# A host-laid attention band, and filler matmuls between dependent matmuls, in a four-stage kernel

**Profiler page.** One profiled execution on the slowest core, in us unless ns is written; L12 is line 12 of the kernel. 1 busy time (PEld: TensorE's weight loads), 2 busy tenths in 40 slices (PEclk: granted clock), 3 DMA queues, 4 the chain that ended last, 5 costly groups with the idle time before them and its releaser, 6 DMA issues. The chain is left out here.

```text
span 216.1 us, 3088 instructions; the slowest of 8 cores (210.7 to 216.1 us)
## 1 busy us (share of the span) xinstructions
PE 184.5 (85%) x1194; PEld 105.3 (49%) x1194; DVE 154.1 (71%) x233; ACT 101.4 (47%) x164; POOL 100.0 (46%) x62
## 2 busy tenths in 40 slices
PE   0897899999999999999989998997565565999994
PEld 0242376655656565657843563444323242554562
DVE  0655779989898895536662228999999999984611
ACT  2001575245866134464311468987746565731320
POOL 1003918999999961011200055068675757630000
PEclk9996999999999999999975899999999999999999
DMA  5980000000000000000003000320000000000001
GB/s 165 261 276 3 3 0 0 5 0 0 5 0 0 3 0 0 3 0 3 0 2 78 22 0 0 85 63 3 0 0 0 0 0 5 0 0 0 0 0 49
DMA packets 2350, 5.57 MB, mean 26 GB/s; under 512 B 416, under 2 KB 928, under 8 KB 2336
## 3 DMA queue, kind: packets, MB, share of 16 engines
q1 hardware_dynamic: 2176, 5.25, 8.6%
q10 hardware_dynamic: 160, 0.13, 0.2%
HBM read 4.33 MB, written 0.26 MB: 21 GB/s over the span
## 5 line engine op out<-in xcount | busy, mean ns | idle before, releaser
L1656 POOL TENSOR_TENSOR hc<-hS,cs 128x1024 f32<-128x1024 f32 (+1 forms) x17 | 35.5, 2096 | 23.0 <-ACT cs L1578 10.5
L664 POOL TENSOR_TENSOR ue<-eT,vT 128x1024 f32<-128x1024 f32 x14 | 39.3, 2845 | 5.5 <-ACT vT L690 5.5
L1646 DVE TENSOR_TENSOR_SCAN hS<-da,PS 128x1024 f32<-128x1024 f32 x16 | 36.6, 2286 | 1.5
L819 PE MATMUL PS<-ue,taps 128*64 128x256 f32 x256 | 31.2, 385 | 0.0
L714 ACT ACTIVATE oTs<-PS 128x1024 f32<-128x1024 f32 x16 | 16.4, 1026 | 29.5 <-PE PS L832 29.5
L1453 PE MATMUL PS<-cst,hc 128*128 128x128 f32 x104 | 14.2, 278 | 15.4 <-POOL hc L1656 15.4
L907 DVE TENSOR_TENSOR on<-PS,rdT 128x1024 f32<-128x1024 f32 x16 | 19.5, 1222 | 8.7 <-PE PS L819 6.9
L1578 ACT ACTIVATE cs<-PS 128x1024 f32<-128x1024 f32 x15 | 15.4, 1024 | 14.4 <-PE PS L1447 14.4
L819 PEld LDWEIGHTS PS<-ue,taps 128*64 128x64 f32 x256 | 16.9, 136 | 9.6 <-issue 2.5
L1453 PEld LDWEIGHTS PS<-cst,hc 128*128 128x128 f32 x104 | 11.2, 140 | 21.4 <-POOL hc L1656 21.4
L896 DVE TENSOR_TENSOR ue<-eT,vT 128x2048 f32<-128x2048 f32 x7 | 20.2, 2887 | 0.0
(11 more groups left out here) (315 smaller groups left out, 300.4 us busy)
## 6 DMA issues: line engine op xcount, KB each, us to landing
x<-in_x SPq DMA_DIRECT2D x4, 512.0 KB, 7.3
cst<-in_consts SPq DMA_DIRECT2D x1, 512.0 KB, 11.3
rope<-in_rope SPq DMA_DIRECT2D x1, 512.0 KB, 4.2
pb<-in_pack_b SPq DMA_DIRECT2D x1, 414.0 KB, 10.5
sel<-in_select SPq DMA_DIRECT2D x1, 288.0 KB, 11.4
stack<-xhi SPq DMA_DIRECT2D x4, 64.0 KB, 2.0
stack<-xmid SPq DMA_DIRECT2D x4, 64.0 KB, 2.0
stack<-xlo SPq DMA_DIRECT2D x4, 64.0 KB, 2.0
```

The costliest lines, as they stand in the source:

```text
L664: G.tensor_tensor(*weighted(s, slice(hh * HH, (hh + 1) * HH)), ALU.mult).then_inc(u_pool, 1)
L819: ins = E.matmul(PS[64 * e:64 * e + 64, BK_CV + 2 * (i % 2) + h // 2, (h % 2) * BD:(h % 2 + 1) * BD], taps[:, hh * HH + h, :, :], ue[:, (2 ...
L1646: V.tensor_tensor_scan(hS[:, n % RING, :], da[:, n % RING, :], banks(b_bank(n)), 0.0, ALU.mult, ALU.add).then_inc(scan_done, 1)
L1656: G.tensor_tensor(hc[:, n % HC_RING, a], hS[:, n % RING, a], cs[:, n % CS_RING, a], ALU.mult).then_inc(hc_done, 1)
```

**Starting point.**

| | before |
|---|---|
| time, three runs | 216.15, 216.86, 217.0 us (median 216.86) |
| profiled execution: its own time | 217.96 us |
| its span, slowest core (core 5) | 216.1 us |
| spans of the eight cores | 210.7 to 216.1 us |
| mean granted TensorE clock of a core | 0.960 to 0.981 |
| busy share on core 5: PE, DVE, ACT, POOL | 85%, 71%, 47%, 46% |
| POOL steps that build `taps`, core 5 | from 19.54 to 27.81 us |

**Task.**

```
x = x + conv_attention(gn(x), ...)   # 3x3 window, 8 heads, softmax over the 9 taps
x = x + whiten_and_gate(gn(x), ...)  # channel covariance over the whole batch, 3 Newton steps, a gate
x = x + mamba(gn(x), ...)            # four groups of 16 channels, 16 states
x = x + rank_conv(gn(x), ...)        # 1x3 and 3x1 convolutions of 8 experts

# in conv_attention
sim_u = unfold(sim, -max) + rel_pos_bias
out   = einsum(softmax(sim_u, 9 taps), unfold(v, 0))
```

**Change tried.** The host now lays the whole band, bias values inside the window and a very negative number outside, as an input `band` of 128 x 512 float32, loaded by one DMA between `pack_a` and `pack_b`. VectorE subtracts the maximum from all of it and ScalarE takes the exponential of all of it; the ten GpSimd steps, the 0/1 band among the constants and `relT` in `pack_a` go. Of the six float32 fillers of 512 columns while `x` loads, the last two go; six of 128 columns come ahead of the first norm's matmul, two behind it, three behind the next, and three ahead of the transposes of the exponentials. In the second stage there are two more bf16 fillers behind the covariance and two in the first Newton step; in the third and fourth one more each in four places, and three more at the end of the third.

```diff
-PACK_A = widths([("vT", DH), ("wk", P), ("qT", HEADS), ("woT", 2 * C), ("rel72", HEADS * WIN),
-                 ("relT", 2 * HEADS * 3)])
+PACK_A = widths([("vT", DH), ("wk", P), ("qT", HEADS), ("woT", 2 * C), ("rel72", HEADS * WIN)])
...
+def lay_band(w):
+
+    rel = w["L0_conv_rel_pos_bias"].reshape(HEADS, 3, 3)
+    p = np.arange(P)
+    r1, w1 = p[:, None, None] // W, p[:, None, None] % W
+    dy, dx = r1 - np.arange(2)[None, :, None], w1 - np.arange(W)[None, None, :] + 1
+    dy, dx = np.broadcast_arrays(dy, dx)
+    inside = (dy >= 0) & (dy <= 2) & (dx >= 0) & (dx <= 2)
+    laid = rel[:, np.clip(dy, 0, 2), np.clip(dx, 0, 2)].transpose(1, 0, 2, 3)
+    return np.ascontiguousarray(np.where(inside[:, None], laid, np.float32(NEG)).reshape(P, HEADS * 2 * W))
...
             eng.dma_start(pa[:, :], inp["pack_a"]).then_inc(load_a, 16)
+            eng.dma_start(taps[:, :, :, :].rearrange("p h r w -> p (h r w)"), inp["band"]).then_inc(load_t, 16)
             eng.dma_start(pb[:, :], inp["pack_b"]).then_inc(load_b, 16)
...
+        def fill(n):
+
+            for _ in range(n):
+                E.matmul(PS[:, 0, 0:P], x[:, 0, 0:P], x[:, 0, 0:P], start=True, stop=True)
+
...
         def gn0_pe(eng):
+            fill(6)
             eng.wait_ge(load_c, 16)
             gn_pe(eng, 0)
+            fill(2)
             eng.wait_ge(load_a, 16)
             eng.wait_ge(qs_ready, 1)
 
             E.matmul(PS[:, 6, 0:HEADS], A["wk"][0:DH, :], qs[:, :], start=True, stop=True).then_inc(simw_ps, 1)
+            fill(3)
...
-            V.tensor_tensor(wrow[:, :, :, :], A["relT"].rearrange("p (r h x) -> p r h x", r=2, x=3),
-                            rmax[:, :].unsqueeze(1).unsqueeze(3).broadcast_to([P, 2, HEADS, 3]),
-                            ALU.subtract).then_inc(taps_in, 1)
+            eng.wait_ge(load_t, 16)
+            t = taps[:, :, :, :].rearrange("p h r w -> p h (r w)")
+            V.tensor_tensor(t, t, rmax[:, :].unsqueeze(2).broadcast_to([P, HEADS, 2 * W]), ALU.subtract).then_inc(taps_in, 1)
...
-    # taps_pool
-            for r in range(2):
-                for dx in range(3):
-                    w = wrow[:, r, :, dx].unsqueeze(2).broadcast_to([P, HEADS, W])
-                    b = band[:, r, dx, :].unsqueeze(1).broadcast_to([P, HEADS, W])
-                    dst = taps[:, :, r, :] if dx == 0 else tapx[:, :, r, :]
-                    pool_link(eng, G.tensor_tensor(dst, w, b, ALU.mult))
-                    if dx:
-                        pool_link(eng, G.tensor_tensor(taps[:, :, r, :], taps[:, :, r, :], tapx[:, :, r, :], ALU.add))
...
+            t = taps[:, :, :, :].rearrange("p h r w -> p (h r w)")
+            S.activation(t, t, ACT.Exp).then_inc(taps_ready, 1)
...
-        WARM = (1, 1, 1, 3)
+        WARM = (1, 1, 1, 1)
...
             values_turned(0)
+            for _ in range(3):
+                E.matmul(PS[:, 6, 0:P], x[:, 0, 0:P], x[:, 0, 0:P], start=True, stop=True)
             eng.wait_ge(es_ready, 2)
...
             ins.then_inc(cov_ps, 1)
+            keep_warm(2, 1)
...
                     E.matmul(PS[:, BK_H, 32:36], w2[:, :, :], hn[:, :], start=True, stop=True).then_inc(y_ps, 1)
+                    keep_warm(2, 1)
...
         def l2_pe(eng):
-            keep_warm(5, BK_Y)
+            keep_warm(6, BK_Y)
...
-            keep_warm(6, BK_Y)
+            keep_warm(7, BK_Y)
             norm0_pe(eng)
-            keep_warm(4, BK_Y)
+            keep_warm(5, BK_Y)
...
-            keep_warm(8, BK_IDLE)
+            keep_warm(11, BK_IDLE)
...
         def l3_pe(eng):
             own_pe(eng, 3)
-            keep_warm(6, BK_IDLE)
+            keep_warm(7, BK_IDLE)
```

More of the change, by code:

```diff
@@ L56 @@
 for _name, _n in (("gnavg", 128), ("eps", 1), ("maskgb", 32), ("mask2", 2), ("mask4", 4), ("mask8", 8),
-                  ("band", 2 * 3 * W), ("ident", 128), ("chavg", 128), ("mask16", 128), ("fold", 128),
+                  ("ident", 128), ("chavg", 128), ("mask16", 128), ("fold", 128),
                   ("avg16", 128), ("group16", 128), ("ones512", 128), ("gnavg2", 128), ("centre", 128)):
@@ L88, in constants @@
     put("maskgb", (gb[None, :] % 8) == 2 * (gb[None, :] // 8) + p[:, None] // 64)
-    r1, w1, w0 = p[:, None, None, None] // W, p[:, None, None, None] % W, np.arange(W)[None, None, None, :]
-    dy, dx = r1 - np.arange(2)[None, :, None, None], np.arange(3)[None, None, :, None] - 1
-    put("band", ((dy >= 0) & (dy <= 2) & (w1 - w0 == dx)).reshape(P, 2 * 3 * W))
     put("eps", GN_EPS)
@@ L138, in lay_a @@
 def lay_a(w):
-    kv, rel = w["L0_conv_w_kv"], w["L0_conv_rel_pos_bias"].reshape(HEADS, 3, 3)
-    dy = np.clip(np.arange(4)[:, None] - np.arange(2)[None, :], 0, 2)
+    kv, rel = w["L0_conv_w_kv"], w["L0_conv_rel_pos_bias"].reshape(HEADS, WIN)
     return {
@@ L147, in lay_a @@
         "rel72": over(rel.reshape(1, HEADS * WIN), P),
-        "relT": np.repeat(rel[:, dy, :].transpose(1, 2, 0, 3).reshape(4, 2 * HEADS * 3), W, 0),
     }
+def lay_band(w):
[7 more added lines that the diff above has]
+    return np.ascontiguousarray(np.where(inside[:, None], laid, np.float32(NEG)).reshape(P, HEADS * 2 * W))
 def lay_b(w):
@@ L256, in program @@
         load_b = sem("load_b")
+        load_t = sem("load_t")
         load_s = sem("load_s")
@@ L264, in program @@
         taps_in = sem("taps_in")
-        taps_exp = sem("taps_exp")
         taps_ready = sem("taps_ready")
@@ L428, in taps_dve @@
             dve_link(eng, V.tensor_scalar(rmax[:, :], rmax[:, :], -HEADROOM, None, ALU.add))
-            V.tensor_tensor(wrow[:, :, :, :], A["relT"].rearrange("p (r h x) -> p r h x", r=2, x=3),
-                            rmax[:, :].unsqueeze(1).unsqueeze(3).broadcast_to([P, 2, HEADS, 3]),
-                            ALU.subtract).then_inc(taps_in, 1)
+            eng.wait_ge(load_t, 16)
+            t = taps[:, :, :, :].rearrange("p h r w -> p h (r w)")
+            V.tensor_tensor(t, t, rmax[:, :].unsqueeze(2).broadcast_to([P, HEADS, 2 * W]), ALU.subtract).then_inc(taps_in, 1)
         def taps_act(eng):
             eng.wait_ge(taps_in, 1)
[L435 to L440, removed]
-            for r in range(2):
-                for dx in range(3):
-                    w = wrow[:, r, :, dx].unsqueeze(2).broadcast_to([P, HEADS, W])
-                    b = band[:, r, dx, :].unsqueeze(1).broadcast_to([P, HEADS, W])
-                    dst = taps[:, :, r, :] if dx == 0 else tapx[:, :, r, :]
-                    pool_link(eng, G.tensor_tensor(dst, w, b, ALU.mult))
-                    if dx:
-                        pool_link(eng, G.tensor_tensor(taps[:, :, r, :], taps[:, :, r, :], tapx[:, :, r, :], ALU.add))
-            eng.sem_inc(taps_ready, 1)
+            t = taps[:, :, :, :].rearrange("p h r w -> p (h r w)")
+            S.activation(t, t, ACT.Exp).then_inc(taps_ready, 1)
         def spread(dst, a, mask, n, w):
@@ L579, in program @@
         rmax = sb0("rmax", [P, HEADS])
-        wrow = sb0("wrow", [P, 2, HEADS, 3])
         taps = sb0("taps", [P, HEADS, 2, W])
-        tapx = sb0("tapx", [P, HEADS, 2, W])
         simp = sb0("simp", [P, HR, W])
@@ L657, in l0_pool @@
             G.memset(vcm[:, :, HP - 1:HP, :], 0.0).then_inc(v_pads, 1)
-            taps_pool(eng)
             eng.wait_ge(u_first, 2)
@@ L1856 @@
     arrays = {"x": inputs["x"], "pack_a": joined(lay_a(inputs)), "pack_b": joined(lay_b(inputs))}
+    arrays["band"] = lay_band(inputs)
     arrays["consts"], arrays["select"], arrays["rope"] = constants()
```

**Effect.** Run time went down by 2.5%.

The changed kernel takes 210.49 us (median of 4 runs, 210.1 to 211.96), the kernel before beside it 216.93 us. The ratio is 0.9753, with a 95% interval of 0.9707 to 0.9799; the quotient of the two medians is 0.9703. The profiled execution took 211.96 us; its cores span 206.0 to 210.2 us (before 210.7 to 216.1), and the slowest is now core 0, with a mean granted clock of 1.000.

What follows compares the result with a forecast made beforehand. It took chains of small dependent operations and TensorE's clock as the bound. First stage 1.0, its clock 1.0, second stage 0.5, less 0.2 us for overrunning fillers, made 2.3 us off: 214.5 us, range 211.3 to 217.3.

Steps and rivals of the forecast that it cites:

- All cores have this drop, and four more fillers are little against the many narrow matmuls ahead of it; I expect it to stay on some core: Second stage: TensorE's clock drop stays on some core, perhaps shortened, despite four more fillers; counted as 0.5 us off.
- Some 3 us if the drop never came: Second stage, about 110 to 120 us: the gain if TensorE kept its full clock, some 3 us.
- 0.7 us from a quiet GpSimd on the logits' chain: First stage: VectorE's small operation and two subtractions speed up without GpSimd steps beside them, 0.7 us off on every core.
- First norm's matmul about 0.3 us earlier, 0.1 us given back: First norm: six short fillers replace two long ones, matmul about 0.3 us earlier; fillers behind may cost 0.1 us.
- 1.0 us from the clock while the logits are made, on the slowest core: First stage: full clock gives about 1.5 us on slowest core 5 only; counted 1.0, as the next core takes over.
- 0.2 us for fillers that overrun: Deduction from the summed gain for fillers that overrun: 0.2 us.
- The strongest way to the other side, 218.3 us from drops that stay and longer rows of fillers at 1.2 GHz: Drops stay, longer filler rows run at 0.46 us each before the next norm: 218.3 us; chance of slower 0.12.
- The prediction's terms other than the second stage: Gains of 1.0 us for the first stage and 1.0 for its clock, less 0.2 us for fillers that overrun.

**Why the prediction was wrong.**

The main cause of the measured outcome is the second stage's clock. Before, TensorE's granted clock fell to 0.50 (1.2 GHz) on all eight cores there, for some ten microseconds on the slowest. What the engine did ahead of the fall was a row of short float32 matmuls with waits for VectorE and ScalarE between them, none longer than about 0.7 us in the last 14 us. With four fillers of 512 columns in two of those waits the clock stays at 1.00 on all eight cores. The four fillers alone, put into the kernel before, gave 211.97 us against 216.84; all of the change but them gave 215.08; the whole change 210.49. The Trainium skill's "TensorE: Matmul & The Clock Gate" (What's actually happening) says that the throttled state is the default and that activity releases it. The traces agree in that the clock fell to 0.50 without the four fillers and stayed at 1.00 with them.

- *"All cores have this drop, and four more fillers are little against the many narrow matmuls ahead of it; I expect it to stay on some core", for 0.5 us.* This step failed. The drop stayed on no core, and the second stage gave 3.9 us. The prediction weighed the fillers against all the work of the stage and had no row for that; the runs showed that four in these two places are enough: in three kernels with them no core of 24 had the drop, in three without them 20 of 22 did. Whether their place in the waits decides, or only their number, no run tested.
- *Some 3 us if the drop never came.* Right in mechanism, and a little small. The stretch from the scaling of the covariance to the third stage's normed input, which holds the product and the fillers that the prediction priced, went from 12.92 to 9.91 us (medians of the cores), 3.0 us. Another 0.9 us came behind it, where the drop still lasted in the kernel before, on core 5 until about 120.8 us.
- *0.7 us from a quiet GpSimd on the logits' chain.* Right in mechanism, with 0.87 us measured on core 5: the two subtractions went from 1.83 to 1.29 us and the small one ahead of them from 0.50 to 0.17 us. On the other cores the small one took 0.17 us already before, and the two subtractions went from 2.04 to 2.15 us down to 1.29, much the same gain. The Trainium skill's "SBUF — State Buffer" (Who interferes with whom) says that a VectorE instruction with two inputs in SBUF contends with a GpSimd instruction that reads SBUF, and that a tensor_reduce never contends. The trace agrees: the subtractions have two such inputs, and the reduction ahead of them took 0.76 us beside GpSimd and 0.75 without. In the time, the band alone isn't resolved: ratio 0.9982, 0.9952 to 1.0012.
- *First norm's matmul about 0.3 us earlier, 0.1 us given back.* So it was on the core with the shortest wait. From the last statistics to the copy of that matmul's result it went from 2.41 to 2.14 us, and from the copy to the scaled weights from 1.44 to 1.52. The long waits didn't go: the longest was 4.34 us, on the slowest core, and is 4.12, again on the slowest.
- *1.0 us from the clock while the logits are made, on the slowest core.* The price isn't shown, and the cause only in part. The lower clock wasn't on the slowest core alone: in the trace before, core 0 had it, too, and made its logits in 2.82 us, where 2.05 is usual and core 5 took 3.73. With the small fillers no core made its logits at a lower clock; with the earlier fillers put back, two did and took 2.73 and 3.60 us, yet the ratio stayed at 0.9756 against 0.9753, since another core was the slowest.
- *0.2 us for fillers that overrun.* Mis-sized where it counts. In the first norm of the slowest core, core 0, the norm's sums were ready at 14.27 us, and the norm's matmul started at 16.46, behind the six new short fillers. So that core lost some 2.0 us against the shortest wait, about as much as the slowest core lost to the long fillers before (1.9 us). In the later stages the longer rows cost nothing that shows: behind the third stage's normed input the cores take 95.5 to 95.6 us with them, and 95.4 to 95.7 with the four fillers but without them.
- *The strongest way to the other side, 218.3 us from drops that stay and longer rows of fillers at 1.2 GHz.* With the four fillers taken out both could be seen, and six fillers ahead of the norm then took 2.74 us instead of 1.47; the time was still 215.08 us, below the kernel before.

The prediction's terms other than the second stage come to 1.8 us. All of the change but the four fillers gave 1.7 us (by its ratio, 1.0 to 2.5); as the split isn't shown, that agreement may be luck.

Left open: which of the two pairs of fillers is needed. In the trace before, the wait of the first pair lies ahead of the fall on all eight cores, that of the second wholly ahead of it on only four. Open, too, is whether the small fillers and the longer later rows make up the difference between the band alone (0.9982) and all but the four fillers (0.9921), whose intervals touch.

**What to carry to other kernels.**

A stretch of dependent small matmuls may have TensorE mostly busy by the profile and still lose its clock at the end: on the slowest core before, it was busy for 3.86 of the 4.00 us from 104 to 108 us and for 3.02 of the next 4.00, in which the clock fell. Read the granted clock by windows on every core, and price a drop by what runs until it ends, fillers ahead of the next norm and the next stage included. Try fillers in the waits ahead of the fall, short enough that the matmul behind them starts when it did. Four of 512 columns were worth 4.5 us of 217 here, by the ratio of 0.9793, and delayed nothing: the stretch takes 9.89 to 9.92 us with them, and 9.91 on the two cores that kept the clock without them. A gain on one core counts only as far as the next core allows.

**What the runs showed that was not expected.**

The drop isn't certain without the fillers. Core 1 with all of the change but the four fillers, and core 4 with the band alone, kept 1.00 through the second stage while the cores beside them fell, though their instructions take the same time up to there (78.1 to 78.2 us from the first weighted values to the scaling of the covariance). The Trainium skill's "TensorE: Matmul & The Clock Gate" (What's actually happening) says that the clock's observation of the engine runs freely and doesn't start anew with the kernel; no run here tests that.

A lower clock elsewhere cost nothing. In the changed kernel core 7 has a granted clock of 0.95 from 124 to 188 us and 0.983 overall, and takes 95.5 us from the third stage's normed input to the end, as do the cores with 1.000.
